# A two-layer gated attention and mixture-of-experts kernel: routing chain rearranged, first layer's gate rows and first gated unit dealt out anew, one idle product fewer

**Profile.** How to read it: one execution, slowest core, us unless ns; L and a number is a source line. 1 busy time by engine, 2 the same in 40 slices (tenths; PEclk the granted TensorE clock), 3 DMA queues, 4 the chain that set the end, 5 groups by cost and what they waited for, 6 DMA issues and landing times.

```text
span 205.1 us, 3102 instructions; the slowest of 8 cores (204.1 to 205.1 us)
## 1 busy us (share of the span) xinstructions
PE 179.6 (88%) x961; PEld 130.2 (63%) x961; DVE 130.5 (64%) x347; ACT 129.5 (63%) x291; POOL 126.8 (62%) x144
## 2 busy tenths in 40 slices
PE   0488898789999799999979899989969999999983
PEld 0356777568888456745664475756837888888861
DVE  1539647686656875588891767446678566566562
ACT  3048728999885747789995797830466354554451
POOL 0459974969579745359989498713034956656550
PEclk9999999999999999999999999999999999999999
DMA  5799999810000000000000000000000000000001
GB/s 117 171 263 307 342 312 339 326 44 3 0 2 0 0 0 3 2 2 0 0 3 0 0 0 3 2 0 3 0 0 0 2 3 0 0 0 0 3 0 53
DMA packets 4994, 11.82 MB, mean 58 GB/s; under 512 B 497, under 2 KB 2290, under 8 KB 4850
## 3 DMA queue, kind: packets, MB, share of 16 engines
q1 hardware_dynamic: 4258, 10.07, 16.1%
q0 software_dynamic: 144, 1.18, 1.7%
q10 hardware_dynamic: 576, 0.38, 0.7%
HBM read 11.36 MB, written 0.26 MB: 57 GB/s over the span
## 4 chain that ended last, share of the span: by engine, by line
PE 53%; ACT 17%; DVE 13%; POOL 7%; issue 5%; DMA 2%; ACTq 0%; DVEq 0%; POOLq 0%
PE bank L765 16%; PE bank L777 10%; ACT sc L1239 6%; PE bank L636 4%; POOL h_lo L531 4%; PE bank L958 3%; PE bank L874 2%; DMA ctxr<-in_ctx 2%; PE bank L749 2%; PE bank L905 2%; PE bank L841 2%; PE bank L925 2%; DVE sc L1661 2%; ACT act_t L1126 1%; POOL rs L519 1%
## 5 line engine op out<-in xcount | busy, mean ns | idle before, releaser
L531 POOL TENSOR_TENSOR h_lo<-h,h_hi 128x512 fp32r<-128x512 f32 x38 | 48.6, 1293 | 32.0 <-ACT h_hi L1136 32.0
L508 POOL TENSOR_TENSOR w_lo<-w_raw,w_hi 128x384 fp32r<-128x384 f32 (+1 forms) x40 | 39.5, 1007 | 9.8 <-DVE g L1515 2.9
L1126 ACT ACTIVATE act_t<-bank 128x512 f32<-128x512 f32 (+2 forms) x42 | 23.9, 579 | 25.3 <-PE bank L765 25.2
L1529 DVE TENSOR_TENSOR h<-act_t,bank 128x512 f32<-128x512 f32 x36 | 24.7, 687 | 22.5 <-ACT act_t L1126 22.4
L539 POOL TENSOR_TENSOR sc<-sc,small 128x320 f32<-128x320 f32 x32 | 22.9, 738 | 11.2 <-DVE small L1672 11.2
L1136 ACT CAST h_hi<-h 128x512 fp32r<-128x512 f32 (+2 forms) x42 | 24.7, 595 | 4.2 <-DVE h L1526 2.0
L765 PE MATMUL bank<-xs_hi,w_hi 128*128 128x512 f32 (+1 forms) x68 | 26.9, 395 | 0.0
L765 PE MATMUL bank<-xs_hi,w_lo 128*128 128x512 f32 (+1 forms) x68 | 26.7, 393 | 0.0
L765 PE MATMUL bank<-xs_lo,w_hi 128*128 128x512 f32 (+1 forms) x68 | 26.7, 393 | 0.0
L1540 DVE TENSOR_TENSOR h<-h,bank 128x512 f32<-128x512 f32 x36 | 24.2, 685 | 2.9
L1239 ACT ACTIVATE sc<-sc,small,rqb 128x320 f32<-128x320 f32 x32 | 20.7, 650 | 4.6 <-DVE small L1665 4.6
(11 more groups left out here) (220 smaller groups left out, 343.0 us busy)
## 6 DMA issues: line engine op xcount, KB each, us to landing
w_raw<-in_w SPq DMA_DIRECT2D x7, 576.0 KB, 19.2
w_raw<-in_w SPq DMA_DIRECT2D x8, 384.0 KB, 9.2
sel<-in_sel POOLq DMA_DIRECT2D x1, 1152.0 KB, 11.7
wa_raw<-in_wa SPq DMA_DIRECT2D x2, 384.0 KB, 13.9
w_raw<-in_w SPq DMA_DIRECT2D x1, 573.0 KB, 23.1
x_res<-in_x SPq DMA_DIRECT2D x2, 128.0 KB, 6.0
wA<-in_wA SPq DMA_DIRECT2D x1, 256.0 KB, 4.2
wo<-in_wo SPq DMA_DIRECT2D x1, 256.0 KB, 11.5
```

The lines of the kernel that those rows point to most:

```text
L508: return pool.tensor_tensor(lo[:, at:at + width], raw[:, at:at + width], hi[:, at:at + width].bitcast(F32), ALU.subtract)
L531: pool.tensor_tensor(h_lo[0:w, u % HS_BUFS, :], h32[0:w, u % H_BUFS, :], h_hi[0:w, u % HS_BUFS, :].bitcast(F32), ALU.subtract).then_inc(S. ...
L1126: act.activation(act_t[0:w, u % 2, part], a_bank(u)[0:w, part], ACT.Silu).then_inc(S.silu, 1)
L1529: ins_ = dve.tensor_tensor(h, a, b, ALU.mult)
```

**Timings so far.**

- time, median of 3 runs: 207.62 us (207.47 to 207.8)
- profiled execution: 207.21 us, span 205.1 us, slowest of 8 cores (204.1 to 205.1)
- TensorE busy: 179.6 us, 88% of the span
- VectorE, ScalarE, GpSimd busy: 130.5, 129.5, 126.8 us
- TensorE idle, freed by the gates g: 2.9 us in 2 places
- TensorE idle, freed by h_lo of GpSimd: 1.5 us in 3 places
- TensorE idle, freed by gT of ScalarE: 1.0 us in 1 place
- VectorE idle ahead of the second batch's rows in layer 1 (L1382, 143.25 us): 1.09 us
- mean granted TensorE clock by core: 0.977 to 0.999

**Task.**

```python
x = x + tanh(g_xattn[0]) * L0_attention(layernorm(x), ctx)       # 16 heads
x = x + tanh(g_ffn[0])   * L0_ffn(layernorm(x))                  # 4 experts of 512, top 2
x = x + tanh(g_xattn[1]) * L1_attention(ctx, layernorm(x))       # 8 heads of 64
x = x + tanh(g_ffn[1])   * L1_ffn(layernorm(x))                  # 8 experts of 341, top 4, and a shared one

def ffn(x):                       # both layers; only layer 1 has the shared expert
    gate  = x @ router_w + bias
    keep  = top_k(gate, K)        # ties go to the lower index
    w     = softmax(gate over the kept experts)          # zero elsewhere
    out   = shared(x) + sum_e w[e] * ((silu(x @ w1[e]) * (x @ w3[e])) @ w2[e])
```

**Patch.**

- The routing chain loses two steps: `is_lt` and the product with the exponentials are one operation, and so are the two products with tanh(g) and the reciprocal. In layer 1 the copy of tanh(g) stands earlier.
- In layer 1 the comparisons of the first batch (two of the four tiles) are made ahead of `route`: its logits, maximum and first comparison ahead of the second batch's rows, its ties behind them, its ranks behind `x_low`. `route` then handles the second batch alone, up to the ranks. Layer 0 still compares all tiles in `route`.
- In layer 0 ScalarE copies gT behind the silu of unit 2 (was 3), the spread of pattern 1 goes one slot later, unit 0 is gated one slot earlier (3), and its high part is made one slot earlier (4).
- ScalarE's casts of layer 1's weights during FFN 0 were two per unit at units 1 to 12. Now there are two at unit 1, none at 2 and 3, three at 4, and two per unit from 5 to 14.
- One of three idle products ahead of `("tq", 0, 0)` in attention 1 is dropped.

```diff
--- before.py
+++ after.py
@@ -85,7 +85,8 @@
 
     def spreads_at(self, u):
 
-        return [p for p, v in enumerate(self.first_unit) if max(v, GATES_IN + 1) == u]
+        return [p for p, v in enumerate(self.first_unit)
+                if max(v, GATES_IN + 1 + (p == 1 and not self.shared)) == u]
 
     @property
     def cols(self):
@@ -99,7 +100,7 @@
         return 2 * self.width[u] + P
 
     def high_slot(self, u):
-        return u + 1 if u < self.gated[0] else max(u + 1, GATES_IN + 2)
+        return u + 1 if u < self.gated[0] else max(u + 1, GATES_IN + 2 - (u == 0))
 
     def down_slot(self, u):
         return u + 4 if u < self.gated[0] else max(u + 3, GATES_IN + 3 + (u - self.gated[0] + 1) // 2)
@@ -793,7 +794,9 @@
                     for q in (0, 1):
                         up_half(u, 0, q, second)
                 pe.wait_ge(S.x_lo, 1)
-                logits(tiles_of(L, 0))
+                mm = logits(tiles_of(L, 0))
+                if L is L1:
+                    mm.then_inc(S.logits, 1)
                 for u, second in halves:
                     up_half(u, 0, 2, second)
                 if L is L0:
@@ -984,7 +987,7 @@
                 turn_rows(1)
                 for w in START[2:]:
                     if w == ("tq", 0, 0):
-                        keep_clock_up(3)
+                        keep_clock_up(2)
                     c_work(w)
                 c_scores(0, 0)
                 c_scores(0, 1)
@@ -1147,14 +1150,14 @@
                 act.preload_act_table_set("silu_and_others")
                 for u in range(L.units):
                     silu(u)
-                    if u == GATES_IN:
+                    if u == (GATES_IN - 1 if L is L0 else GATES_IN):
                         act.wait_ge(S.gates_turned, 1)
                         act.copy(gT[:, :], bank[G_BANKS[0]][:, :]).then_inc(S.gT, 1)
                     for v in range(L.units):
                         if L.high_slot(v) == u:
                             h_high(v)
                     if L is L0:
-                        for v in (2 * u - 2, 2 * u - 1):
+                        for v in {1: (0, 1), 2: (), 3: (), 4: (2, 3, 4)}.get(u, (2 * u - 5, 2 * u - 4)):
                             if 0 <= v < L1.units:
                                 w1_hi_part(v)
                 for v in range(L.units):
@@ -1482,35 +1485,57 @@
                 S, E, G, sh = S_OF[L.name], L.E, L.gates, L.shared
                 hot = ghot[:, :, sh:sh + E]
 
+                bias, tri = ("router_b", "tri0") if L is L0 else ("routing_bias", "tri1")
+
+                def pairs(ts):
+                    flat_gt, flat_eq = cmp_gt[:, ts, 0:E * E], cmp_eq[:, ts, 0:E * E]
+                    gt, eq = (a.rearrange("p t (a b) -> p t a b", a=E) for a in (flat_gt, flat_eq))
+                    l, n = lg[:, ts, 0:E], ts.stop - ts.start
+                    return (gt, eq, flat_eq, l.unsqueeze(2).to_broadcast([P, n, E, E]),
+                            l.unsqueeze(3).to_broadcast([P, n, E, E]))
+
+                def logits_in(ts):
+                    two = bank[X_BANK][:, 0:2 * TILES * E].rearrange("p (t e) -> p t e", t=TILES)[:, ts, :]
+                    l = lg[:, ts, 0:E]
+                    link(dve.tensor_tensor(l, two[:, :, E:2 * E], wide(row(bias), ts.stop - ts.start), ALU.add))
+                    link(dve.tensor_tensor(l, two[:, :, 0:E], l, ALU.add))
+                    link(dve.tensor_reduce(gred[:, 0, ts], l, AX.X, ALU.max))
+
+                def wins(ts):
+                    gt, eq, flat_eq, other, mine = pairs(ts)
+                    dve.tensor_tensor(gt, other, mine, ALU.is_gt)
+
+                def ties(ts):
+                    gt, eq, flat_eq, other, mine = pairs(ts)
+                    link(dve.tensor_tensor(eq, other, mine, ALU.is_equal))
+                    link(dve.tensor_tensor(flat_eq, flat_eq, wide(C(tri), ts.stop - ts.start), ALU.mult))
+                    link(dve.tensor_tensor(gt, gt, eq, ALU.add))
+
+                def ranks(ts):
+                    link(dve.tensor_reduce(hot[:, ts, :], pairs(ts)[0], AX.X, ALU.add))
+
+                first, second = slice(0, 2), slice(2, TILES)
+
                 def route():
 
-                    dve.wait_ge(S.logits, 1)
-                    two = bank[X_BANK][:, 0:2 * TILES * E].rearrange("p (t e) -> p t e", t=TILES)
-                    l, d = lg[:, :, 0:E], lgd[:, :, 0:E]
-                    bias, tri = ("router_b", "tri0") if L is L0 else ("routing_bias", "tri1")
-                    link(dve.tensor_tensor(l, two[:, :, E:2 * E], wide(row(bias), TILES), ALU.add))
-                    link(dve.tensor_tensor(l, two[:, :, 0:E], l, ALU.add))
-                    link(dve.tensor_reduce(gred[:, 0, :], l, AX.X, ALU.max))
-                    dve.tensor_tensor(d, l, gred[:, 0, :].unsqueeze(2).to_broadcast([P, TILES, E]), ALU.subtract)\
-                       .then_inc(S.shifted, 1)
-                    flat_gt, flat_eq = cmp_gt[:, :, 0:E * E], cmp_eq[:, :, 0:E * E]
-                    gt, eq = (a.rearrange("p t (a b) -> p t a b", a=E) for a in (flat_gt, flat_eq))
-                    other = l.unsqueeze(2).to_broadcast([P, TILES, E, E])
-                    mine = l.unsqueeze(3).to_broadcast([P, TILES, E, E])
-                    dve.tensor_tensor(gt, other, mine, ALU.is_gt)
-                    link(dve.tensor_tensor(eq, other, mine, ALU.is_equal))
-                    link(dve.tensor_tensor(flat_eq, flat_eq, wide(C(tri), TILES), ALU.mult))
-                    link(dve.tensor_tensor(gt, gt, eq, ALU.add))
-                    link(dve.tensor_reduce(hot, gt, AX.X, ALU.add))
-                    link(dve.tensor_scalar(hot, hot, float(L.K), None, ALU.is_lt))
+                    late = slice(0, TILES) if L is L0 else second
+                    dve.wait_ge(S.logits, 1 if L is L0 else 2)
+                    logits_in(late)
+                    dve.tensor_tensor(lgd[:, :, 0:E], lg[:, :, 0:E], gred[:, 0, :].unsqueeze(2).to_broadcast([P, TILES, E]),
+                                      ALU.subtract).then_inc(S.shifted, 1)
+                    wins(late)
+                    ties(late)
+                    ranks(late)
+                    if sh:
+                        dve.tensor_copy(ghot[:, :, 0:1], tg[:, L.g:L.g + 1].unsqueeze(1).to_broadcast([P, TILES, 1]))
                     dve.wait_ge(S.gate_exp, 1)
-                    link(dve.tensor_tensor(hot, hot, gex[:, :, 0:E], ALU.mult))
+                    link(dve.scalar_tensor_tensor(out=hot, in0=hot, scalar=float(L.K), in1=gex[:, :, 0:E],
+                                                  op0=ALU.is_lt, op1=ALU.mult))
                     link(dve.tensor_reduce(gred[:, 1, :], hot, AX.X, ALU.add))
                     link(dve.reciprocal(gred[:, 2, :], gred[:, 1, :]))
-                    link(dve.tensor_scalar(gred[:, 2, :], gred[:, 2, :], tg[:, L.g:L.g + 1], None, ALU.mult))
-                    if sh:
-                        dve.tensor_copy(ghot[:, :, 0:1], tg[:, L.g:L.g + 1].unsqueeze(1).to_broadcast([P, TILES, 1]))
-                    link(dve.tensor_tensor(hot, hot, gred[:, 2, :].unsqueeze(2).to_broadcast([P, TILES, E]), ALU.mult))
+                    link(dve.scalar_tensor_tensor(out=hot, in0=hot, scalar=tg[:, L.g:L.g + 1],
+                                                  in1=gred[:, 2, :].unsqueeze(2).to_broadcast([P, TILES, E]),
+                                                  op0=ALU.mult, op1=ALU.mult))
                     link(dve.tensor_copy(g2[:, :, 0:G], ghot[:, :, 0:G]))
                     dve.tensor_tensor(g2[:, :, G:2 * G], ghot[:, :, 0:G], g2[:, :, 0:G].bitcast(F32), ALU.subtract)\
                        .then_inc(S.gates, 1)
@@ -1540,8 +1565,14 @@
                     dve.tensor_tensor(h, h, bank[G_BANKS[p % 2]][0:w, :], ALU.mult).then_inc(S.gated, 1)
 
                 if L is L1:
+                    dve.wait_ge(S.logits, 1)
+                    logits_in(first)
+                    wins(first)
                     rows_in(slice(2, TILES), 7, 2).then_inc(S.rows, 1)
+                    ties(first)
                 x_low(L, 1)
+                if L is L1:
+                    ranks(first)
                 route()
                 def last_unit(u):
 
@@ -1567,7 +1598,7 @@
                         continue
                     hidden(u)
                     for v in range(L.units):
-                        if max(v, GATES_IN + 1) == u:
+                        if max(v, GATES_IN + 1 - (v == 0)) == u:
                             gate(v)
                 if L is L0:
                     dve.wait_ge(c_ctx_read, 1)
```

**After the run.** Faster: a run takes 1.5% less time than it did.

The changed kernel takes 204.65 us against 207.68 us before, measured side by side: a ratio of 0.9852 (95% interval 0.9835 to 0.987), 3.0 us or 1.5% less. The profiled execution took 204.58 us, with spans of 201.2 to 202.5 us by core (204.1 to 205.1 before) and a mean granted clock of 0.977 to 1.000 (0.977 to 0.999 before).

The account below looks back on a forecast made before the run. TensorE, busy for 88% of the span, was taken to bound the kernel. FFN 0 1.0, ramp 0.5 and FFN 1 1.2 give 2.7 us off 207.62; with 0.2 taken off for hand-overs, 205.1 us, range 204.3 to 206.3.

Parts of the forecast that it names:

- the new dealing: FFN 0: the earlier gT copy takes about 0.8 of TensorE's 0.95 us wait; GpSimd and ScalarE take about 0.2 back.
- layer 1's routing: FFN 1: cheaper comparisons, fewer operations and an earlier tanh(g) copy save 1.2 us, all within TensorE's 1.81 us gate wait.
- The step that failed: FFN 0: two removed routing steps, 0.23 us each with hand-over, save about 0.45 us of TensorE's wait for the gates.
- 0.8 us for the earlier gT: FFN 0: gT copied a unit earlier removes about 0.8 of TensorE's 0.95 us wait, as unit 4 must finish first.
- The 0.2 us that the prediction took back for GpSimd and ScalarE: FFN 0: GpSimd's 1.3 us low parts and ScalarE's three casts at unit 4 cost about 0.2 us.
- the 0.2 us taken off without need: Whole kernel: 0.2 us subtracted from the summed gain of 2.7 us, for hand-overs.
- The premise: Both FFNs: the chain of waits runs through TensorE once the gates are in, so time taken from its waits reaches the end.
- 0.65 us for the batches: FFN 1: five comparison steps at an estimated 0.29 us over 128 elements, instead of 0.42 over 256, save about 0.65 us.
- 0.45 for the fused steps: FFN 1: the two fused routing steps save 0.45 us within TensorE's wait for the gates.
- 0.1 for the moved copy: FFN 1: placing the copy of tanh(g) earlier saves 0.1 us within TensorE's wait for the gates.
- The ramp: Ahead of the transposes of q in attention 1: dropping one idle product worth 0.86 us gains 0.5 us.
- The way to slower: Fewer idle products lower the clock in or behind the ramp, first-batch comparisons delay second-batch rows: about 208.6 us, chance of slower 0.03.

**Why the prediction was right, and where it was not.**

**The outcome.** The kernel went from 207.68 to 204.65 us, forecast were 205.1 us and a range of 204.3 to 206.3. The main cause is the new dealing of work in the first FFN (when ScalarE copies the turned gates, gT, and when it casts layer 1's weights, and when unit 0 is gated and split into high and low part), not the shorter routing chain of that FFN. With the early gT copy, the early gate of unit 0 and the casts all put back as before, the first FFN took 39.37 us instead of 37.89, 1.48 us of the 3.06 us gained, and the kernel stood at 0.992 of the kernel before instead of 0.9852. The rest is 1.02 us from layer 1's routing, 0.45 us from the idle product, and 0.11 to 0.14 us from the shorter chain in layer 0.

**The step that failed: 0.45 us for the shorter chain in FFN 0.** The prediction read TensorE's 1.05 us wait for the gates and took the saving in full. The gates did come 0.41 us earlier. But with the fused steps alone taken apart again, FFN 0 was only 0.14 us longer, and with the old dealing under the short chain it was 0.11 us shorter than before. The work that was late was ScalarE's, and that starts from its own table load. The chain of waits of the changed kernel (core 3) shows it:

```profile
32.99 0.64 DVE lgd L1524
33.63 0.02 issue
33.65 0.21 ACT gex L1149
33.87 0.02 issue
33.88 1.28 ACT L1150
35.17 0.01 issue
35.18 1.08 ACT act_t L1129 x2
```

From `lgd` on, the chain goes through the exponential, the table load and the silus, beside the comparisons, ranks and gates and not through them. A wait of TensorE for the gates that ends earlier only becomes a wait for gT or for the silu of unit 3: with the old dealing under the short chain, the wait for the gates was 0.62 us instead of 1.05, and the wait for gT 1.26 us instead of 0.95. In the changed kernel, too, TensorE's weight loads stand idle for 0.40 us for gT and then for 0.31 us for that silu.

What still comes through goes by one link. In the kernel's code the silu of unit 2 waits until VectorE has made h of unit 0, and VectorE makes that behind the gates. The kernel before, then the changed one (core 3, logits at 32.03 and 32.37 us):

```profile
35.96 2.10 DVE L1529 TENSOR_TENSOR h<-act_t,bank 128x512 f32<-128x512 f32 x3
36.74 0.60 ACT L1126 ACTIVATE act_t<-bank 128x512 f32<-128x512 f32 x1
```

```profile
35.90 1.28 DVE L1554 TENSOR_TENSOR h<-act_t,bank 128x512 f32<-128x512 f32 x2
36.96 0.61 ACT L1129 ACTIVATE act_t<-bank 128x512 f32<-128x512 f32 x1
```

One h takes 0.69 us. With the long chain it ends 4.62 us behind the logits and the silu begins at 4.71. With the short chain it ends at 4.22 us, but the silu begins at 4.59, behind ScalarE's own casts. So ScalarE gains 0.12 us of the chain's 0.41, close to the 0.11 to 0.14 measured.

The Trainium skill, "ScalarE: Activation LUTs", section "What ACT_TABLE_LOAD costs", gives about 1283 ns for the load itself, and this trace agrees with 1.28 us. The same section adds a drain of about 1380 ns to each switch; here the load begins 0.02 us behind the exponential and the silu 0.01 us behind the load, so no such time is to be seen.

**The term that was mis-sized: the new dealing.** The prediction counted 0.8 us for the earlier gT less 0.2 for what GpSimd and ScalarE take back, 0.6 in all; it is 1.48 us. Two things were missed. First, the four casts at units 2 and 3 stood in ScalarE's queue ahead of work TensorE needs: with them alone put back, TensorE stood 0.82 us for a silu and FFN 0 lost 0.41 us. With the old dealing ScalarE was never idle between its table load and the copy of gT, which began 6.39 us behind the logits (38.78 less 32.39), against 5.08 in the changed kernel (37.45 less 32.37). Second, the 0.64 us wait for the first low part went too, as unit 0 is gated and split a unit earlier. The prediction did not name this wait for GpSimd's h_lo, which stands in the kernel before (core 3):

```profile
43.95 0.50 PE L777 MATMUL bank<-h_lo,w_hi 128*128 128x512 f32 x1 [0.64 <-POOL h_lo L531]
```

With only the gates' place put back, waits of 0.44 us for gT and 0.63 for that low part returned and FFN 0 lost 0.78. The 0.2 us that the prediction took back for GpSimd and ScalarE was about right: TensorE now waits 0.28 us for a later unit's low part, which in the chain of waits stands behind ScalarE's three casts at unit 4 and a low part ahead of it. The casts moved to units 13 and 14 (two and one) cost nothing: the end of the FFN took the same time before and after (the paragraph on the premise has it). The Trainium skill, "TensorE: Matmul & The Clock Gate", section "Architectural detail: the array is 16× 32×32, not 1× 128×128", says that ScalarE works off its queue strictly in order. The trace agrees: the casts, whose readers come far later, run ahead of gT wherever they are issued ahead of it.

These two errors, 0.3 too much and 0.9 too little, left FFN 0 at 1.59 us where 1.0 was forecast. That the total came out near the forecast is partly luck: the 0.3 us too much for this chain and 0.2 us too much for layer 1 cover part of the 0.9 us too little for the dealing and of the 0.2 us taken off without need.

**The premise: TensorE's idle time reaches the end.** The prediction said that the chain of waits runs through TensorE once the gates are in. For the last 11.75 us of FFN 0 it does not: there it goes through GpSimd's low parts of 1.3 us, its weight splits and VectorE's last low part. The gain came through all the same, since that row starts from a product of TensorE's, and it took 11.75 us before (58.72 to 70.47 us, core 3) and after (57.49 to 69.24).

**Layer 1's routing: right in its steps, 0.2 us too large.** Forecast were 0.65 us for the batches, 0.45 for the fused steps and 0.1 for the moved copy. With the batches alone undone, 0.60 us came back: 0.70 in the chain, less 0.10 us by which the first batch's comparisons hold the second batch's logits back. With the fused steps alone undone, 0.43. The copy gained nothing, since it was moved to another place in the same chain and takes 0.08 us of it in either. Here, unlike in layer 0, the fused steps count in full, because ScalarE falls idle and waits for the product h of the first shared unit, which VectorE makes behind the gates (changed kernel, core 3):

```profile
148.73 0.62 ACT L1139 CAST h_hi<-h 128x512 fp32r<-128x512 f32 x1 [0.88 <-DVE h L1551]
```

This wait was 1.29 us with the fused steps apart and 1.54 us with the routing in one piece (core 5 of each).

**The ramp: right in size, and in one of its two waits.** Forecast were 0.5 us of the product's 0.86, because ScalarE was held for only 0.33 us ahead of its copy of the turned q and 0.28 us ahead of kcT. The product put back costs 0.46 us. It lies at the first: from ScalarE's `kv_hi` to that copy it is 0.90 us with three idle products and 0.45 us with two, while the wait ahead of kcT is still 0.27 us in the changed kernel.

**The way to slower did not come.** The clock and the second batch's rows were the risks named. The mean granted clock by core is 0.977 to 1.000 with two idle products and 0.980 to 0.997 with three, and the middle of attention 1 takes 58.18 us before and after. The second batch's logits came only 0.10 us later behind its rows. The 0.2 us taken off for hand-overs was not needed either: each stage's gain reaches the end whole.

**What to carry to other kernels.**

A wait row names the engine that released, not what is worth shortening. Before counting a shorter chain, follow the chain of waits past it: if another engine works without idle time from an event that the change does not move (here a table load), the gain turns into the next wait. In an in-order queue, work that nobody needs soon must be counted as delay for everything issued behind it. Here moving it paid where that queue had no idle time, between the table load and the copy of gT, and cost nothing where it had some. Put back one at a time, two parts of a change can cost less than together, as each already gives what both would share. Cut the span at events that both kernels have: stretches here agree between cores within 0.09 us where whole times have intervals of 0.2%.

**What the runs showed that was not expected.**

- Under the old dealing, a chain of gates 0.41 us shorter moved the FFN by 0.11 us; a reordering that removes no work moved it by 1.48 us. The parts of the reordering cost 0.41 and 0.78 us when put back one at a time, and 1.48 us together.
- VectorE steps of 64, 128 and 256 elements per partition took 0.22, 0.29 and 0.42 us. Two batches of 128 need 0.16 us more work per step than one of 256, and still win where one of them fits in idle time.
- Stretches with a fixed order of work took the same time in all eight kernels (middle of attention 1, 58.18 to 58.19 us; FFN 1 behind its gates, 50.73 to 50.76). The start ahead of the logits varied by 1.1 to 1.5 us between the cores of one execution.
